# Attention phases without engine loops, with a feature-first context whose remainder GpSimd makes

### What is the reference?

```python
x = x + xattn0(layernorm(x), ctx_1024)        # 16 heads of 16; k and v come from ctx_1024
x = x + experts0(layernorm(x))                # top 2 of 8, plus a shared expert
x = x + xattn1(layernorm(x), ctx_1024)
n1 = ln(layernorm(x), ln1_g, ln1_b)
x = layernorm(x) + sum over m of mha_m(n1) * router_prob[m]   # m = 0, 1
x = x + experts1(ln(x))
def attention(q, k, v):
    return softmax(q @ k.T / sqrt(16)) @ v    # per head, 128 x 128 scores
```

### What does the change do?

The engine loops of `attention_phase` are gone: every engine's steps are written out one after the other, with constant semaphore values and addresses. The host hands the context over feature-first, so fills 2 and 3 vanish: ScalarE copies the high part from the loaded tile in SBUF, and GpSimd subtracts to make the remainder.

```diff
-def steps(eng, n_steps, first_step, loop_first, program):
-    turns = (n_steps + first_step - loop_first) // BODY
-    last_loop = loop_first + turns * BODY
-    for i in range(first_step, loop_first):
-        program(i, None)
-    with eng.Fori(0, turns) as turn:
-        for i in range(loop_first, loop_first + BODY):
-            program(i, turn)
-    for i in range(last_loop, n_steps + 4):
-        program(i, None)
...
-    FILLS0 = [2, 3, 0, 1, 4, 5, 6, 7, 8, 9] if U == 1 else [0, 1, 4, 5, 6, 7, "R", 8, 9]
+    FILLS0 = [0, 1, 4, 5, 6, 7, 8, 9] if U == 1 else [0, 1, 4, 5, 6, 7, "R", 8, 9]
-    FIRST_FILLS = [2, 3, 0, 1] if U == 1 else [2, 0, 1, 3]
+    FIRST_FILLS = [None, None, 0, 1] if U == 1 else [2, 0, 1, 3]
...
-            ctx_in = sb("ctx_in", [P, 2, G, D], F32)
+            ctx_in = sb("ctx_in", [P, 2, KC, T], F32)
...
                         if m >= 2:
-                            wait_apart(sp, fill_ready, fl(m - 2, 3, turn), sp_passed)
-                        sp.dma_start(ctx_in[:, m % 2, :, :], context[bass.ds(m * G + pos(turn, 2 * G), G)].rearrange("b t d -> t b d")).then_inc(ctx_loaded[m % 2], 16)
+                            wait_apart(sp, xT_lo_done, gr(2, m, -4), sp_passed)
+                        sp.dma_start(ctx_in[:, m % 2, :, :], context[:, :, bass.ds(m * G, G), :].rearrange("c p b t -> p c (b t)")).then_inc(ctx_loaded[m % 2], 16)
...
-                    elif k in (2, 3):
-                        wait(pe, ctx_loaded[m % 2], at(m, 16, turn, 16 * (m // 2 + 1)))
-                        for b in range(G):
-                            last = pe.transpose(r[:, b * P:(b + 1) * P], ctx_in[:, m % 2, b, (k - 2) * P:(k - 1) * P], ident[:, :])
...
-                steps(pe, N, first_step, loop_first, program)
+                for i in range(first_step, N + 4):
+                    program(i)
...
+                def context_hi(m, c):
+                    if not ug_valid(m):
+                        return
+                    wait(act, ctx_loaded[m % 2], 16 * (m // 2 + 1))
+                    if m >= 1:
+                        wait(act, fill_ready, fl(m - 1, 9))
+                    act.activation(cT_hi[:, c, :], ctx_in[:, m % 2, c, :], ACT.Copy).then_inc(xT_hi_done, 1)
...
-                            if U == 1 or j > 0:
-                                fill_out(m, FIRST_FILLS[j - (U - 1)], turn)
+                            if U == 1 and j < KC:
+                                context_hi(m, j)
+                            elif j > 0:
+                                fill_out(m, FIRST_FILLS[j - (U - 1)])
...
-                            hi, lo = (nT_hi, nT_lo) if k < 2 else (cT_hi, cT_lo)
-                            wait(dve, xT_hi_done, gr(4, m, turn, FILLS0.index(k) - 3))
-                            dve.tensor_tensor(lo[:, k % 2, :], r[:, :], hi[:, k % 2, :], ALU.subtract).then_inc(fill_freed, 1)
+                            wait(dve, xT_hi_done, gr(4, m, k - 1))
+                            dve.tensor_tensor(nT_lo[:, k, :], r[:, :], nT_hi[:, k, :], ALU.subtract).then_inc(fill_freed, 1)
...
+                    if U == 1 and r == 0 and ug_valid(m):
+                        for c in range(KC):
+                            wait(pool, xT_hi_done, gr(4, m, c - 3))
+                            pool.tensor_tensor(cT_lo[:, c, :], ctx_in[:, m % 2, c, :], cT_hi[:, c, :], ALU.subtract).then_inc(xT_lo_done, 1)
...
-    w = {"x": a["x"], "ctx": a["ctx_1024"]}
+    w = {"x": a["x"], "ctx": a["ctx_1024"].transpose(2, 0, 1).reshape(KC, P, B, P)}
```

More of the change, by code:

```diff
@@ L224, in attention_phase, with ub, gr, fl @@
         STACK = 16 * 2 * len(Q_SLOTS)
[L227 to L235, removed]
+        def ub(per, i, c=0):
+            return per * i + c
+        def gr(per, m, c=0):
+            return per * (m // U + 1) + c
+        def fl(m, k, c=0):
+            return fidx(m, k) + 1 + c
         def flat(tile):
             return tile[:, :, :].rearrange("p u b -> p (u b)")
[L240 to L248, removed]
+        def ug_valid(m):
+            return 0 <= m < NM
+        def ub_valid(i):
+            return 0 <= i < N
         with nc.Block() as block:
@@ L273, in _, with program @@
                 sp.dma_start(rows, one_row[:, :].rearrange("p (o t) -> p o t", o=1).to_broadcast([PARTS, 2 * H * 4, T // 4])).then_inc(ones_stacked, 16)
-                def program(i, turn):
-                    if ub_valid(i + 1, turn):
+                def program(i):
+                    if ub_valid(i + 1):
                         k, b = (i + 1) // G % 2, (i + 1) % G
-                        wait(sp, mT_done, ub(1, i + 2, turn))
+                        wait(sp, mT_done, ub(1, i + 2))
                         sp.dma_start(qs[ROWS:ROWS + PARTS, k, :, b * P:(b + 1) * P], mT[:, (i + 1) % 2, :]).then_inc(negmax_stacked[(i + 1) % 2], 16)
@@ L291, in program @@
                     m = (i + 11 + lead + mix_lead) // G
-                    if (i + 11 + lead + mix_lead) % G == 0 and ug_valid(m, turn) and m % U == 0:
+                    if (i + 11 + lead + mix_lead) % G == 0 and ug_valid(m) and m % U == 0:
                         g = m // U
                         if mix is not None and m >= 2:
-                            wait_apart(sp, mix_stored[m % 2], at(m, 16, turn, 16 * (m // 2)), sp_passed)
+                            wait_apart(sp, mix_stored[m % 2], 16 * (m // 2), sp_passed)
@@ L307, in program @@
                     m, stage = (i + 5) // G, (i + 5) % G
-                    if ug_valid(m, turn):
+                    if ug_valid(m):
                         half, r = stage // 2, stage % 2
                         if m >= 2:
-                            wait_apart(sp, st_ready, ub(4, 4 * m - 6 + 2 * half, turn), sp_passed)
-                        wait(sp, part3_done, at(m, 8, turn, 4 * m + 2 * r + KC))
+                            wait_apart(sp, st_ready, ub(4, 4 * m - 6 + 2 * half), sp_passed)
+                        wait(sp, part3_done, 4 * m + 2 * r + KC)
@@ L351, in product, with fill @@
                     return last
-                def fill(m, k, turn):
-                    if not ug_valid(m, turn) or not has(m, k):
+                def fill(m, k):
+                    if not ug_valid(m) or not has(m, k):
                         return
@@ L380, in fill @@
                     elif k == "R":
-                        wait(pe, mean_done, gr(2, m, turn))
+                        wait(pe, mean_done, gr(2, m))
                         for b in range(G):
@@ L391, in fill, with scores @@
                     last.then_inc(fill_ready, 1)
-                def scores(i, j, turn):
+                def scores(i, j):
                     k, b = i // G % 2, i % G
@@ L397, in scores @@
                     if b % 2 == 0 and j == 0:
-                        wait(pe, stacked[k][b // 2], at(m, STACK, turn, STACK * (m // 2 + 1)))
-                    wait(pe, max_done, ub(4, i, turn, j - 1))
+                        wait(pe, stacked[k][b // 2], STACK * (m // 2 + 1))
+                    wait(pe, max_done, ub(4, i, j - 1))
                     for h in range(HB * j, HB * j + HB):
@@ L404, in scores, with scores_turned @@
                     last.then_inc(s_ready, 1)
-                def scores_turned(i, j, turn):
+                def scores_turned(i, j):
                     k, b = i // G % 2, i % G
                     if j == 0:
-                        wait(pe, negmax_stacked[i % 2], at(i, 16 * BODY // 2, turn, 16 * (i // 2 + 1)))
-                    wait(pe, exp_done, ub(4, i, turn, j - 1))
+                        wait(pe, negmax_stacked[i % 2], 16 * (i // 2 + 1))
+                    wait(pe, exp_done, ub(4, i, j - 1))
                     for h in range(HB * j, HB * j + HB):
@@ L416, in scores_turned, with weigh @@
                     last.then_inc(st_ready, 1)
-                def weigh(i, j, turn):
+                def weigh(i, j):
                     k, b, m = i // G % 2, i % G, i // G
                     if j == 0:
-                        wait(pe, o_un_done, ub(1, i, turn))
-                        wait(pe, fill_freed, fl(m, 8 + b // 2, turn))
-                    wait(pe, exp_done, ub(4, i, turn, j + 1))
+                        wait(pe, o_un_done, ub(1, i))
+                        wait(pe, fill_freed, fl(m, 8 + b // 2))
+                    wait(pe, exp_done, ub(4, i, j + 1))
                     for q in range(HB):
@@ L429, in weigh, with turn_normalised @@
                     last.then_inc(pv_done, 1)
-                def turn_normalised(i, turn):
+                def turn_normalised(i):
                     d = i - 2
-                    wait(pe, o_tok_done, ub(1, d + 1, turn))
-                    if ub_valid(i + 1, turn):
-                        wait(pe, mT_done, ub(1, i + 2, turn))
+                    wait(pe, o_tok_done, ub(1, d + 1))
+                    if ub_valid(i + 1):
+                        wait(pe, mT_done, ub(1, i + 2))
                     for c in range(KC):
@@ L444, in program @@
```

(179 more changed lines are left out.)

187 lines of the change are left out of this document (90 added, 97 removed).

### What did one profiled run look like?

How to read it: one execution, slowest core, us unless ns; L and a number is a source line. 1 busy time by engine, 2 the same in 40 slices (tenths; PEclk the granted TensorE clock), 3 DMA queues, 4 the chain that set the end, 5 groups by cost and what they waited for, 6 DMA issues and landing times. The chain is left out here.

```text
span 4074.0 us, 108288 instructions
## 1 busy us (share of the span) xinstructions
PE 3525.6 (87%) x32452; PEld 2845.8 (70%) x32453; DVE 2562.5 (63%) x5724; ACT 1710.0 (42%) x3522; POOL 1468.0 (36%) x2973
## 2 busy tenths in 40 slices
PE   6999992689899993898898499999999994779999
PEld 4676762579799993666665377777776773679998
DVE  5776767744344443777775477777777775954444
ACT  3555550133333331455554255555555552013333
POOL 3333337066233334555552333333333333301110
PEclk9999995599999996999999699999999997579999
DMA  5665554445222225677774444444444443423332
GB/s 134 150 155 142 144 130 149 124 92 114 76 75 76 76 73 135 164 183 179 177 170 108 95 129 121 128 120 125 119 127 123 122 122 100 139 88 94 93 95 84
DMA packets 719529, 493.83 MB, mean 121 GB/s; under 512 B 85081, under 2 KB 706521, under 8 KB 719337
## 3 DMA queue, kind: packets, MB, share of 16 engines
q1 hardware_dynamic: 683161, 438.57, 41.0%
q0 software_dynamic: 36176, 52.66, 5.1%
HBM read 192.79 MB, written 93.46 MB: 70 GB/s over the span
## 5 line engine op out<-in xcount | busy, mean ns | idle before, releaser
L539 ACT ACTIVATE mha_probs<-mha_ST 128x512 f32<-128x512 f32 x512 | 304.1, 594 | 305.6 <-PE mha_ST L414 300.6
L1567 DVE TENSOR_TENSOR experts_xT_lo<-experts_PX,experts_xT_hi 128x256 fp32r<-128x256 f32 x264 | 112.1, 425 | 481.8 <-ACT experts_xT_hi L1549 481.8
L1544 ACT ACTIVATE experts_hid<-experts_PH 128x512 f32<-128x512 f32 x264 | 157.9, 598 | 559.1 <-PE experts_PH L1504 559.1
L539 ACT ACTIVATE xattn_probs<-xattn_ST 128x512 f32<-128x512 f32 x512 | 303.8, 594 | 200.6 <-PE xattn_ST L414 199.9
L695 DVE TENSOR_REDUCE xattn_nmax<-xattn_S 128x4 f32<-128x512 f32 x512 | 346.4, 680 | 12.7 <-PE xattn_S L402 12.2
L695 DVE TENSOR_REDUCE mha_nmax<-mha_S 128x4 f32<-128x512 f32 x512 | 339.4, 681 | 8.0 <-PE mha_S L402 7.5
L1528 PE MATMUL experts_PY<-experts_wd_hi,experts_hT_hi 128*128 x1056 | 318.9, 302 | 0.1
L1528 PE MATMUL experts_PY<-experts_wd_lo,experts_hT_hi 128*128 x1056 | 297.5, 282 | 0.0
L1528 PE MATMUL experts_PY<-experts_wd_hi,experts_hT_lo 128*128 x1056 | 296.9, 281 | 0.0
L428 PE MATMUL xattn_PO<-xattn_probs,xattn_v_aug 128*32 128x128 f32 x4096 | 225.9, 295 | 0.0
L402 PE MATMUL mha_S<-mha_ks,mha_qs 96*128 96x128 bf16 x2048 | 205.7, 224 | 20.4 <-DMA mha_ks<-mha_k_parts 18.8
(11 more groups left out here) (299 smaller groups left out, 10347.0 us busy)
## 6 DMA issues: line engine op xcount, KB each, us to landing
xattn_qs<-xattn_q_parts SPq DMA_DIRECT2D x384, 128.0 KB, 2.7
xattn_ks<-xattn_k_parts SPq DMA_DIRECT2D x384, 128.0 KB, 2.6
mha_qs<-mha_q_parts SPq DMA_DIRECT2D x384, 128.0 KB, 2.5
mha_ks<-mha_k_parts SPq DMA_DIRECT2D x384, 128.0 KB, 2.6
expert_rows_scratch<-experts_y_out SPq DMA_DIRECT2D x136, 128.0 KB, 1.9
xattn_ctx_in<-in_ctx SPq DMA_DIRECT2D x32, 512.0 KB, 5.2
x_scratch<-xattn_y_out SPq DMA_DIRECT2D x128, 128.0 KB, 2.0
route_x_in<-x_scratch SPq DMA_DIRECT2D x32, 512.0 KB, 4.5
```

What stands on the lines that cost most here:

```text
L539: act.activation(probs[:, i % 2, HB * j:HB * j + HB, :].rearrange("p h q -> p (h q)"), ST[j % 2][:, :], ACT.Exp, scale=float(HD) ** -0.5). ...
L1544: act.activation(hid[:, i % 2, :], PH[i % 2][:, :], ACT.Gelu).then_inc(gelu_done, 1)
L1567: dve.tensor_tensor(xT_lo[:, k, :, :].rearrange("p c t -> p (c t)"), PX[k][:, 0:D], xT_hi[:, k, :, :].rearrange("p c t -> p (c t)"), ALU.s ...
```

### How long did it take before?

| What | Before |
|---|---|
| Median time, three runs | 4090.51 us |
| The profiled execution: own time / span | 4076.02 us / 4074.0 us |
| TensorE busy, share of the span | 3525.6 us, 87% |
| VectorE | 2562.5 us, 63% |
| ScalarE | 1710.0 us, 42% |
| GpSimd | 1468.0 us, 36% |
| DMA, mean over the span | 121 GB/s |
| Instructions in the profile | 108288 |

### Faster or slower?

The kernel now needs 1.0% less time.

The changed kernel takes 4042.94 us (median of four, 4035.7 to 4050.86) against 4086.25 us before: a ratio of 0.9895, 95% interval 0.9872 to 0.9917. A fourth run of the kernel before has moved its median from 4090.51 to 4086.25 us. The change took 43 us off where 68 us were forecast. The profiled execution took 4035.7 us, its span is 4034.0 us. TensorE is busy 3477.3 us, VectorE 2526.3, GpSimd 1552.6.

The account below looks back on a forecast made before the run. TensorE was taken to set the pace in all three attention phases; 50 us in the first cross-attention, 12 in the second and 6 in self-attention gave 68 us off 4090.5: about 4022 us, likely 3970 to 4066.

Parts of the forecast that it names:

- Jumps of the first phase, 20 us of gaps and 10 us of clock: First cross-attention: written out, TensorE's 3.3 us gaps per jump back go, 20 us over six turns, plus about 10 us of clock.
- The context's transposes, 20 us in the first phase: First cross-attention: the context's transposes leave TensorE; some 20 us of 27 us for sixteen groups count.
- The second cross-attention, 12 us: Second cross-attention: half the removed transposes stood ahead of TensorE's wait for GpSimd's maximum, so only the wait grows; 12 us gained.
- the forecast's way to a slower kernel: Straight code waits for instructions, first phase wins only 20 us; GpSimd's remainders prolong second phase's wait, 45 us; 4115 us; slower 0.07.
- Self-attention, 6 us for its loop: Self-attention: TensorE was busy 763 of 800 us at clock 0.99, so the phase loses only its loop, 6 us.

### Why was the prediction right in direction and too large?

Faster was forecast, by 68 us to 4022 us; the kernel came to 4043 us, 43 us or 1.1% faster, which is clear of noise (ratio 0.9872 to 0.9917).

The main cause of the gain: in the first cross-attention the kernel before fetched TensorE's loop again at each jump. It stood still twice at each jump, 3.3 us in all, and ran at the low clock (0.50) for a while behind. That phase went from 530.7 to 496.1 us, 34.6 of the 40 us that the two profiled executions differ by. Either half of the change alone removes these stops: with straight code and the old context the phase took 501.6 us, with the new context and the loops kept 495.4 us.

- *Jumps of the first phase, 20 us of gaps and 10 us of clock.* Right in kind and in sum. With the loops written out and the context left as it was, the phase lost 29.1 us, the granted clock there rose from 0.96 to 1.00, and no wait for issue was left. But six turns have five jumps back: the gaps were 16.3 us in the whole phase, and 13 us are left for the clock and whatever else changed.
- *The context's transposes, 20 us in the first phase.* This step failed. With straight code in both, taking them away shortened the phase from 501.6 to 496.1 us: 5.5 us. Two reasons are seen for the 15 us missing. Their busy time, 14.4 us in eleven groups at full clock or 21 us for sixteen, counts what overlaps with the next matmuls; from start to start four of them took 0.49 us, about 16 us for sixteen groups (an estimate from one group). And the first four of a group stood where TensorE next needs VectorE's normalised output. Without them it arrives early and waits: 13.9 us instead of 7.6 us in the whole phase, 6 us more. These leave 9 to 10 us where 5.5 us were measured; the rest is not located. Issuing a value projection in the slot that they left won 5.1 us. The prediction applied to the second phase that work ahead of a wait is worth nothing, and did not look for the same in the first.
- *The second cross-attention, 12 us.* Right: 561.6 to 549.4 us. TensorE waits once per group for GpSimd's parts of the maximum, 3.0 us before and 3.3 us after. The context change alone gave 11.3 us with the loops kept, and 8.5 us with straight code on both sides. Moving the remainder from GpSimd to VectorE left that wait at 3.4 us, so the remainder (1.28 us on GpSimd, 1.4 us forecast) does fit in behind it; that it would prolong the wait was the other half of the forecast's way to a slower kernel.
- *Self-attention, 6 us for its loop.* Failed: 0.2 us. Its jumps had cost nothing that shows: the larger instruction queue moved 8 packets in 800 us, none of them from 2500 to 3200 us, against 42 in 360 us in the first phase. The trace of the kernel before showed it already: TensorE's waits for no releaser there are seven of at most 0.2 us, 1.3 us in all.
- *The forecast's way to a slower kernel, straight code that waits for its instructions.* It did not come. With only the loops written out, 32 packets were fetched in the 360 us, and TensorE had no wait for issue.
- *The rest of the program* took 7 us more in the profiled execution after than in the one before; it is mostly the same code (with the first and last steps of each phase), and this part varies between 1936 and 1945 us over the eight kernels.

One thing the sum took for granted was also wrong: that the two halves add. With the context changed and all loops kept, the kernel took 4041.3 us, as fast as with both halves. The smaller body was not fetched again (7 packets in 360 us), so the straight code had nothing left to win in the first phase, and no gain from it shows in the others. The context alone would have brought what the change brought; the straight code alone brought less (4054.4 us, a ratio of 0.9911).

### What carries over to other kernels?

Before unrolling a loop, look for idle time without a releaser at its jump and count the packets of the instruction queue in the same stretch: where neither was there, unrolling won nothing that these runs could show. Packets alone are no sign, as straight code has them too. Work taken from an engine counts only as far as what it does next is ready earlier; follow the slot to the next wait, in each phase by itself, and price it from the start of its first instruction to the start of the next work, not by busy time. When two edits may remove the same stall, run each alone before adding them.

### What did the runs show of the hardware?

Loops of nearly equal length were treated differently. TensorE's 1,623-instruction body was fetched again at each turn in the first phase and not in the second, where a body of the same length runs; 1,583 instructions were not fetched again in either, nor 1,599 in self-attention. Which of length and place decides for TensorE stays open. The packets of the larger instruction queue hold 16 KB each (0.69 MB in 42), and a jump that had to fetch stopped TensorE twice: at the one shown by 1.89 and 1.70 us, some 3.5 us apart. One body of GpSimd, 296 instructions, stopped at its jumps at one place in the program (10.7 us in four) and not at another; the smaller instruction queue moved 38 packets there instead of 17 (1640 to 2200 us).

The Trainium skill, "Runtime: NRT & Kernel Launch", section "Instruction fetch mechanics", says that the instruction memory is refilled in blocks of 16 KiB and that a taken branch to a target outside its window has to fetch before going on; the trace agrees with the block on the larger queue and, in the first phase of the kernel before, with the stall; in its other two phases no packet came at the jumps, and there the measurement decides. The same section of the Trainium skill gives TensorE room for 2,048 instructions, by which the body of 1,623 would fit; here it was fetched again in one phase and not in another, and the measurement decides.
